# Two-layer cross-attention with experts: a third query buffer, keys loaded by halves of the heads, the maximum two heads ahead

### What does this kernel compute?

```python
x = x + attention(layernorm(x), ctx, ctx, wq0, wk0, wv0, wo0, mask)        # layer 0
x = x + experts_top2_of_8(layernorm(x), gate0, gate_up0, down0)
x = x + attention(layernorm(x), ctx, ctx, Wq, Wk, Wv, Wo, biases, mask)    # layer 1
x = x + experts_top8_of_64(layernorm(x), gate1, gate_up1, down1) + shared_expert(layernorm(x))

# attention: queries, keys and values by head, then
scores = einsum('bhqd,bhkd->bhqk', Q, K) / sqrt(16)
attn = softmax(where(mask, scores, low))
out = einsum('bhqk,bhkd->bhqd', attn, V) @ Wo
```

### Which lines change?

Queries are made two rows ahead instead of three, so that each layer has 11 phases (r = -2 to 8) instead of 12, and `q_stack` has three buffers. The keys are loaded in halves of 8 heads: the first half of the next unit as soon as this unit's heads 0 to 7 have been read, the second at the head of the phase. The scores for the maximum run two heads ahead of those for the exponential, and their split, transposes, copy and DMA into `q_stack` are inside the loop. The queries' loads move from ScalarE's queue to SyncE's, by halves, right behind their spills. The first scatter tile of a row moves to the end of the router's phase. In SBUF, the normalized front row and the remainders of the splits are written in place, and weights that were to lie in `fore` lie in the third query buffer (layer 1) and in the mask (layer 0).

```diff
-    EW_FORE = 12
-    EW = EW_FORE + 16
+    QS = 3
+    EW_FORE = 8
+    EW = EW_FORE + 20
-    Q_SPILLS = 3 * 16
+    Q_SPILLS = 6 * 16
+    LEAD = 2
-    PHASES = range(-3, B + 1)
+    PHASES = range(-2, B + 1)
-        q_stack = [sb(f"q_stack{j}", [P, H, T], BF16) for j in range(2)]
+        q_stack = [sb(f"q_stack{j}", [P, H, T], BF16) for j in range(QS)]
-        W0_FORE = 6
+        W0_FORE = 4
-            return [l * B + j if 0 <= j < B else None for j in (r + 1, r, r + 2, r + 3, r - 1)]
+            return [l * B + j if 0 <= j < B else None for j in (r + 1, r, r + 2, r + 2, r - 1)]
...
SyncE
+                def keys_in(dst, sem, u, half_):
+                    heads = slice(half_ * (H // 2), (half_ + 1) * (H // 2))
                     for g, slot in enumerate(K_PAIRS):
+                        sp.dma_start(dst[2 * DH * g:2 * DH * (g + 1), heads, :],
+                                     k_scratch[ds(u, 1), slot:slot + 2, :, heads, :]...).then_inc(sem, 16)
+                def queries_out_and_in(r, u_q, m):
+                    wait_apart(sp, z["q_split"], past("q_split", u_q * 2 + m + 1))
...
+                    for part in range(3):
+                        sp.dma_start(q_scratch[row_q % B, slot, :, heads, :]..., q_parts[:, part, m, :])...
+                    wait_apart(sp, z["q_spilled"], (u_q * 2 + m + 1) * (Q_SPILLS // 2) + 16)
+                    for g, slot in enumerate(Q_PAIRS):
+                        sp.dma_start(q_stack[row_q % QS][2 * DH * g:2 * DH * (g + 1), heads, :],
+                                     q_scratch[row_q % B, slot:slot + 2, :, heads, :]...)...
...
                     with sp.Fori(0, n) as i:
                         if row_a is not None:
-                            wait_apart(sp, z["k_spilled"], (own + 1) * K_SPILLS[l] + 16)
-                            load_keys(k_max, z["k_max_in"], r + 1, i)
+                            keys_in(k_max, z["k_max_in"], keys_unit(own_a), 1)
                         if row_b is not None:
-                            load_keys(k_exp, z["k_exp_in"], r, i)
+                            keys_in(k_exp, z["k_exp_in"], keys_unit(own_b), 1)
...
(context, x, front x, mask, v_now, then the spills of keys and values)
...
+                        if row_a is not None:
+                            wait_apart(sp, z["a_scores"], past("a_scores", u_a * UNITS + UNITS // 2 + 1))
+                            if row_k is not None:
+                                wait_apart(sp, z["k_spilled"], (own_k + 1) * K_SPILLS[l] + 16)
+                            keys_in(k_max, z["k_max_in"], keys_unit(own_a + 1), 0)
+                        if row_b is not None:
+                            wait_apart(sp, z["b_scores"], past("b_scores", u_b * UNITS + UNITS // 2 + 1))
+                            keys_in(k_exp, z["k_exp_in"], keys_unit(own_b + 1), 0)
                         if row_q is not None:
+                            for m in range(KD):
+                                queries_out_and_in(r, u_q, m)
...
GpSimd
                     if r == B:
-                        scatter(row_c - 1, range(0, 1))
+                        scatter(row_c - 1, range(1, 2))
                     scores(r)
                     if r >= 2:
-                        scatter(row_c - 1, range(1 if r == B else 0, TT))
-                scatter(l * B + B - 1, range(TT))
+                        scatter(row_c - 1, range(2 if r == B else 1, TT))
+                    if r >= 1:
+                        scatter(row_c, range(TT if r == B else 1))
...
TensorE
-                    for h in range(H):
-                        if row_a is not None:
+                    for h in range(-LEAD, H):
+                        if row_a is not None and h + LEAD < H:
                             for half_ in range(2):
-                                scores_for_maximum(base_a, mask_keys, h, half_)
-                        if row_b is not None:
+                                scores_for_maximum(own_a, base_a, mask_keys, h + LEAD, half_)
+                        if row_b is not None and h >= 0:
...
-                            if h < 2:
-                                keys(u_k, q_done, u_c, h)
-                            elif h < 4:
-                                values(u_k, h - 2)
+                            if h in (1, 2):
+                                keys(u_k, q_done, u_c, h - 1)
+                            elif h == 3:
+                                for t in range(KT):
+                                    values(u_k, t)
...
+                        if row_a is not None and h == H - 1:
+                            maximum_transposed(u_a)
...
ScalarE
+                def maximum_kept(u):
+                    wait_apart(act, z["max_rows"], u * 16 + 16)
+                    act.wait_ge(z["mT_ps"], u + 1)
+                    act.activation(mT[:, :], y_mT, ACT.Copy).then_inc(z["mT_kept"], 1)
+                    act.wait_ge(z["mT_kept"], past("mT_kept", u + 1))
+                    act.dma_start(q_stack[row_a % QS][ROW_MAX:ROW_END, :, :], mT[:, :]).then_inc(z["max_rows"], 16)
...
-                if row_k is not None:
-                    if row_b is not None:
-                        wait_apart(act, z["b_scores"], ...)
-                    wait_apart(act, z["q_spilled"], ...)
-                    queries_in(row_k, 0)
...
-                if row_k is not None:
-                    queries_in(row_k, 1)
...
VectorE
-                    for h in range(H):
-                        if row_a is not None:
-                            for v in (2 * h, 2 * h + 1):
+                    for h in range(-LEAD, H):
+                        if row_a is not None and h + LEAD < H:
+                            for v in (2 * (h + LEAD), 2 * (h + LEAD) + 1):
...
-                    if row_a is not None:
-                        maximum(st)
+                        if row_a is not None and h == H - LEAD:
+                            maximum(st)
```

More of the change, by code:

```diff
@@ L130, in build @@
         gate1 = sb("gate1", [P, KD, E1 + 1])
-        fore = sb("fore", [P, 12288])
+        fore = sb("fore", [P, 9728])
         x_front = fore[:, 0:1024].rearrange("p (t n) -> p t n", t=TT)
[L134 to L148, removed]
+        xnT_front = fore[:, 1024:2048].rearrange("p (k t) -> p k t", k=KD)
+        q_f = fore[:, 2048:3072].rearrange("p (m t) -> p m t", m=KD)
+        q_parts = fore[:, 3072:4608].bitcast(BF16).rearrange("p (a m t) -> p a m t", a=3, m=KD)
+        ctx_chunk = fore[:, 4608:5120].rearrange("p (k t) -> p k t", k=KD)
+        k_f = fore[:, 5120:5632].rearrange("p (m t) -> p m t", m=KD)
+        k_parts = fore[:, 5632:6400].bitcast(BF16).rearrange("p (a m t) -> p a m t", a=3, m=KD)
+        keym_i = fore[:, 6400:6656].bitcast(I32)
+        onT = fore[:, 6656:7680].rearrange("p (t k c) -> p t k c", t=TT, k=KD)
+        act1 = fore[:, 6656:8704].rearrange("p (k t) -> p k t", k=SHK)
+        mask_q = fore[:, 7680:9728].bitcast(BF16).rearrange("p (t s) -> p t s", t=TT)
+        down_s = fore[:, 8704:9728].rearrange("p (k n) -> p k n", k=SHK)
+        keym = fore[:, 6400:6656]
         key_rows = sb("key_rows", [P, CH], BF16)
@@ L453, in _ @@
                 sp.wait_ge(at[l]["k_spilled"], 16)
-            for name in ("v_spilled", "q_spilled"):
+            for name in ("v_spilled", "q_spilled", "max_rows"):
                 sp.dma_start(spare[:, 0:1], consts[0:1, 0:1]).then_inc(common[name], 16)
@@ L457, in _ @@
             sp.wait_ge(s["info_made"], 1)
+            for l in range(2):
+                if l:
+                    sp.wait_ge(s["table_filled"], (NT + 1) * 32 + 32)
+                past_rows = nc.s_assert_within(sp.snap(chunks(sp, l)[0] * B), B, B * NCH,
+                                               skip_runtime_bounds_check_because="chunks of all rows")
+                load(k_scratch[ds(past_rows, 1), :, :, 0:H // 2, :].rearrange("c a d h t -> (c a d) h t"),
+                     blank.bitcast(BF16).rearrange("p (h t) -> p h t", h=2)[0:4 * DH, 0:1, :].to_broadcast((4 * DH, H // 2, CH)),
+                     s["table_filled"])
+                load(key_scratch[ds(past_rows, 1), :, :].rearrange("c a t -> (c a) t"), blank.bitcast(BF16)[0:3, 0:CH],
+                     s["table_filled"])
             def rows(l):
@@ L465, in tokens, with keys_unit @@
                     return table[b % B * T:(b % B + 1) * T, :].rearrange("(t p) n -> p t n", p=P)
-                def load_keys(dst, sem, r, i):
+                def keys_unit(u):
+                    return nc.s_assert_within(sp.snap(u), 0, B * NCH, skip_runtime_bounds_check_because="chunks of all rows")
+                def keys_in(dst, sem, u, half_):
+                    heads = slice(half_ * (H // 2), (half_ + 1) * (H // 2))
                     for g, slot in enumerate(K_PAIRS):
-                        sp.dma_start(dst[2 * DH * g:2 * DH * (g + 1), :, :],
-                                     k_scratch[r, ds(i, 1), slot:slot + 2, :, :, :].rearrange("c a d h t -> (c a d) h t")
```

(91 more changed lines are left out.)

159 lines of the change are left out of this document (71 added, 88 removed).

### What does the profiler show before the change?

One profiled execution on the slowest core, in us unless ns is written; L12 is line 12 of the kernel. 1 busy time (PEld: TensorE's weight loads), 2 busy tenths in 40 slices (PEclk: granted clock), 3 DMA queues, 4 the chain that ended last, 5 costly groups with the idle time before them and its releaser, 6 DMA issues. The chain is left out here.

```text
span 1969.4 us, 28046 instructions
## 1 busy us (share of the span) xinstructions
PE 1385.0 (70%) x7187; PEld 848.2 (43%) x7230; DVE 887.3 (45%) x2548; ACT 653.9 (33%) x1214; POOL 701.9 (36%) x639
## 2 busy tenths in 40 slices
PE   0457778778778837888842569898898898528860
PEld 0223434434434326777631234544544453317650
DVE  7254555564555432233221557666566653303330
ACT  0213334334233413111111246556455456103220
POOL 0110102122121246444421211265466356575672
PEclk9878899898898968999976799999999899669995
DMA  3253532543462237655635542573655430209978
GB/s 102 64 134 87 140 95 80 131 110 107 119 198 63 72 109 203 165 129 126 170 75 139 133 112 61 140 212 110 160 127 164 99 107 1 94 15 274 279 118 171
DMA packets 153923, 246.01 MB, mean 125 GB/s; under 512 B 23725, under 2 KB 124251, under 8 KB 146618
## 3 DMA queue, kind: packets, MB, share of 16 engines
q1 hardware_dynamic: 98282, 143.44, 25.1%
q0 software_dynamic: 38176, 47.72, 13.0%
q10 hardware_dynamic: 17328, 53.26, 9.3%
HBM read 146.54 MB, written 136.86 MB: 144 GB/s over the span
## 5 line engine op out<-in xcount | busy, mean ns | idle before, releaser
L1451 DVE TENSOR_REDUCE mxu<-sc 128x2 f32<-128x512 f32 x512 | 330.2, 686 | 274.7 <-PE sc L764 265.7
L1167 ACT ACTIVATE work<-yy 128x512 f32<-128x512 f32 x512 | 279.2, 596 | 446.7 <-remote 180.9
L658 POOL DMA_INDIRECT slot_rows<-xw_row,slots x320 | 314.0, 981 | 115.6 <-issue 95.1
L764 PE MATMUL sc<-k_max,q_stack 96*128 96x256 bf16 (+1 forms) x1024 | 198.6, 290 | 72.1 <-DVE mxu L1451 29.0
L772 PE MATMUL yy<-q_stack,k_exp 102*128 102x512 bf16 x512 | 186.4, 402 | 25.7 <-DMA q_stack<-mT 14.8
L760 PE MATMUL sc<-fore,ident_b 128*128 x256 | 106.2, 415 | 111.8 <-DMA k_exp<-k_scratch 64.0
L764 PEld LDWEIGHTS sc<-k_max,q_stack 96*128 96x128 bf16 (+1 forms) x1024 | 96.8, 103 | 189.3 <-issue 79.2
L670 POOL MEMSET ot<- 128x2048 f32 x16 | 28.9, 1804 | 367.8 <-PE sc L1009 367.8
L685 POOL DMA_INDIRECT row_table<-work,idx x72 | 111.1, 1543 | 135.9 <-DVE work L1688 119.0
L1027 PE MATMUL sc<-work,fore 128*128 128x256 f32 x576 | 135.5, 390 | 3.3 <-issue 2.6
L786 PE MATMUL mm<-work,v_now 128*32 128x512 f32 x1024 | 134.3, 608 | 4.1 <-ACT work L1167 2.4
(11 more groups left out here) (245 smaller groups left out, 2270.8 us busy)
## 6 DMA issues: line engine op xcount, KB each, us to landing
q_stack<-q_scratch ACTq DMA_DIRECT2D x96, 256.0 KB, 8.1
q_scratch<-fore SPq DMA_DIRECT2D x48, 256.0 KB
k_max<-k_scratch SPq DMA_DIRECT2D x48, 256.0 KB, 4.0
k_exp<-k_scratch SPq DMA_DIRECT2D x48, 256.0 KB, 8.7
fore<-in_w SPq DMA_DIRECT2D x32, 384.0 KB, 5.6
slot_rows<-work ACTq DMA_DIRECT2D x8, 1284.0 KB, 6.1
work<-slot_rows SPq DMA_DIRECT2D x64, 160.5 KB, 3.9
work<-slot_rows SPq DMA_DIRECT2D x37, 265.0 KB, 3.2
```

The source lines that it names most:

```text
L658: pool.indirect_dma_start(out=slot_rows[l], out_offset=bass.IndirectOffsetOnAxis(ap=slots[b % 2][:, t, k:k + 1].bitcast(U32), axis=0), in_ ...
L764: last = pe.matmul(sc_a[v % 2][:, t, :], q_a[0:rows, h, columns], k_max[0:rows, h, :], start=bool(l), stop=bool(l) or t == 1)
L1167: act.activation(probs[:, h % RING, c, :], sc_b[c], ACT.Exp).then_inc(z["exp_done"], 1)
L1451: dve.tensor_reduce(mxu[:, 2 * (v % 2):2 * (v % 2) + 2, v // 2], sc_a[v % 2], AX.X, ALU.max).then_inc(z["a_read"], 1)
```

### How fast was the old version?

| | |
|---|---|
| time, median of 3 runs | 1976.82 us (1962.34 to 1977.47) |
| the profiled execution, its own time | 1971.23 us |
| its span in the trace | 1969.4 us |
| mean granted clock of TensorE | 0.876 of full speed |
| TensorE, busy | 1385.0 us (70%) |
| VectorE, busy | 887.3 us (45%) |
| ScalarE, busy | 653.9 us (33%) |
| GpSimd, busy | 701.9 us (36%) |
| maxima on VectorE (L1451), 512 of 686 ns | 330.2 us |
| indirect scatters on GpSimd (L658), 320 of 981 ns | 314.0 us |

### What happened to the run time?

The edit saved 4.7% of the run time.

| | before | after |
|---|---|---|
| median of 4 runs, us | 1977.14 (1962.34 to 1982.17) | 1881.41 (1879.23 to 1884.35) |
| span of the profiled execution, us | 1969.4 | 1878.5 |
| mean granted clock of TensorE | 0.876 | 0.891 |
| TensorE busy, us | 1385.0 (70%) | 1388.5 (74%) |

The ratio is 0.9529, with a 95% interval of 0.9476 to 0.9581: 4.7% faster, at nearly the same busy time of TensorE. The forecast was 1840 us with a range of 1785 to 1905. So the time lies in the range, and the gain, 96 us, is seven tenths of the 137 us that were forecast.

A forecast was written before the change was run, and what follows sets the result against it. The prediction took TensorE's waits at phase heads, mainly for keys, and the filling phases as the time to win. Savings of 57 + 23 + 10 + 50 + 10 = 150 us, with 137 kept, gave 1840 us, range 1785 to 1905.

The forecast's parts named there:

- Layer 0's waits for the keys: Heads of six steady phases of layer 0: loading half the keys ahead takes off about 57 us of TensorE's waits.
- One filling phase fewer in each layer: Start of each layer: one filling phase less, queries' DRAM round trip exposed instead of the keys'; 25 us a layer, 50 in all.
- The queries' round trip in the steady phases: Between queries' split and next phase: 11 us exposed in each of 16 phases would lose 176 us, giving 2003; mostly covered expected.
- The scatters at the end: End of layer 1: GpSimd scatters 48 blocks in a row instead of 56, at 1.28 us each, saving 10 us.
- The start of layer 1: Start of layer 1: loading half of the keys ahead also cures the 23.2 us of waits there.
- The row of the maximum inside the loop: Layer 1's steady phases: bringing the maximum's row in inside the loop saves its waits of 10.1 us.
- The 13 us kept back for all losses: Whole kernel: of 150 us summed, 137 kept, for VectorE's maxima, query loads queued behind waits and layer 1's little idle time.

### Why was the prediction right in its time and wrong in some of its steps?

The kernel got 4.7% faster, 1977.1 to 1881.4 us, and the main cause is that the first half of the keys is loaded ahead of their phase: with both key buffers loaded whole at the head of a phase again, the changed kernel took 1953.2 us, 71.8 more. Without the lead of the maximum the same undoing cost 74.2 us (1859.9 to 1934.1). That figure holds inside this change, whose SyncE queue puts query loads as well as spills ahead of such key loads; the prefetch alone, added to the kernel before, was not tried. It was forecast at 57 us in layer 0 and 23 at the start of layer 1.

- **Layer 0's waits for the keys, forecast at 57 us: right, and a little small.** The seven phases from the second on went from 483.7 to 421.6 us, 62.1 less. Four phases with waits of 8.1 to 10.9 us became 10.2 to 13.1 us shorter. In the one with the wait of 10.85 us, 12.6 shorter, the granted clock had fallen to 0.50 (1.2 GHz) in the wait and stayed there for the first 8 us of work after it, which is the likely reason; but with the keys loaded whole again in the changed kernel, four waits of 5.4 to 7.5 us cost only 0.2 to 0.4 us more than their length, and two of 7.1 and 17.0 us less than it. The next two phases, with waits of 10.3 and 9.2 us, became only 5.6 and 3.3 us shorter. In the first of them the last row's queries are made now, which before stood one phase earlier; the second is not explained. That the array runs at 1.2 GHz after it has been idle and at 2.4 when it is kept busy is what the Trainium skill says, in "TensorE: Matmul & The Clock Gate", Part 1: The HAM clock gate; the trace agrees (0.50 behind the wait of 10.85 us, 1.00 throughout in one phase without it).
- **One filling phase fewer in each layer, forecast at 50 us (an estimate), with the queries' round trip through DRAM exposed in the place of the keys': right.** From TensorE's first matmul to the first scores of layer 0 it is 57.0 us after 79.1, and from the end of layer 0's experts to the first scores of layer 1 56.5 after 80.8: 46.6 us in both. The wait before the first scores of layer 0 is 17.8 us after 18.0, and the profile still names the maximum's keys; but SyncE issued their load at 94.3 us, behind the queries' spills and loads (80.1 to 93.2), with the keys' own spills issued by 75.0. So the queries' round trip is in that wait, by way of the queue.
- **The queries' round trip in the steady phases, feared as the way to a slower kernel: it did not happen.** TensorE waited for the queries' loads twice in the whole kernel, 4.7 us together, both times while a layer filled.
- **The scatters at the end, forecast at 10 us: right, a little less.** From the last phase's transposes to the end of the scatters it was 94.8 us before and 86.6 after, 8.1 less. The experts behind them took 2.8 us more, which no run explained.
- **The start of layer 1, where loading half of the keys ahead was forecast to save the two waits of 23 us: wrong, 5 us.** The phase with a wait of 13.6 us became 9.2 us shorter. In the stretch with the wait of 9.6 us, waits of 4.9 us for the first half of the keys and 3.3 us for queries took its place, and it got 4.1 us longer (86.5 and 90.6 us from the first scores on).
- **The row of the maximum inside the loop, forecast to save 10.1 us in layer 1: this is the step that failed most.** Those waits did go, but the five steady phases got 23.7 us longer, 364.1 to 387.8. The forecast read the change as one that takes waits away there. The scores for the maximum run two heads ahead, so six units of them (a unit is half a head) stand in front of a phase's first exponential, paced by VectorE reductions of 687 ns; the first scores for the exponential came 6.8 us or more after the phase's head, later than with the waits for the row before (2.4 to 6.5). Around that head the granted clock fell to 0.50 (1.2 GHz) in some phases as well; the longest of them, 80.6 us, had 0.89 in the mean. With no lead the kernel took 1859.9 us, 21.5 less than the change, its first such scores came at 2.8 to 3.7 us, and layer 1's five phases took 363.8 us. With the lead in layer 0 alone it took 1864.1, and those phases 363.2. The transposes of the row inside the loop are enough in layer 1, as no wait for the row is left there with no lead either; the lead buys nothing there. But 363.8 us is as long as before, so the forecast 10.1 us weren't gained without the lead either: the split of the maximum inside the loop brought waits of 3.5 us of its own, and the fourth of the five phases now makes the last row's queries, which before stood one phase earlier (with no lead it is 2.6 us longer than before, with the lead 8.6). The 13 us kept back for all losses were too few for this one. The keys' matmuls one head later also play a part: back where they were, layer 1's five phases took 8.3 us less, but the whole kernel 1876.7 us, which is not clearly less than the change.
- **The prologue, not in the forecast at all.** The third query buffer needs its rows 96 to 127 filled, 8.5 us on VectorE ahead of the masks for which TensorE waits (first matmul at 42.6 us, before 34.1). With that fill on GpSimd the first matmul was at 34.06 us and the kernel took 1874.1 us, 7.3 less, which the spread of the runs does not pin down closer.

The sum was 150 us, less 13. Counted from the trace, the losses are 23.7 us in layer 1's phases, 8.5 in the prologue, 4.1 in layer 1's start and 2.8 in the experts at the end, 39 us, three times what was kept back; the gains come to 130. The time fell into the range because the range was 120 us wide, with its upper edge 65 us above the forecast; that is luck as far as the losses go, since of the two largest the one in layer 1's phases had been forecast as a gain and the prologue's stood nowhere.

How much of layer 1's loss is order and how much is clock can only be estimated from phases at one clock: at 0.98 the order costs 2.9 us of a phase, and phases at 0.94 and 0.89 are another 2.6 and 4.0 longer. No run held the clock fixed.

### What carries over to other kernels?

When an engine stands still at the head of each phase for a load, and the buffer can't be doubled, load half of it as soon as that half has been read: here that was worth 72 us, inside this change. But a stage that runs ahead needs a consumer with time to spare just there. Ask which engine paces the units that now stand in front of the critical one, and try the lead by itself in each layer. And look at the prologue when a buffer is added: what fills it may stand on the path to the first matmul. When a pipeline is made shorter by a phase, its work moves into a phase that stays: here the last row's queries.

### What did the runs show of the hardware?

- A VectorE memset of 32 x 8192 bf16 is recorded at 6.88 us, but the next one starts 8.54 us after it. The Trainium skill, "VectorE: DVE Perf Modes", Zero memsets can be issued as uint32 (trn2), says that a memset takes one cycle an element whatever the type; at the 0.96 GHz that the Trainium skill gives for VectorE in "Trainium Kernel Development and Optimization", NeuronCore Architecture, this makes 8.53 us, an estimate; the trace's distance of the starts, 8.54 us, agrees. The record alone is too short.
- The same fill on GpSimd is recorded at 6.92 us; the spans that the profile gives for GpSimd are rough.

```profile
1.14 6.92 POOL L659 MEMSET q_stack<- 32x8192 bf16 x1
```

- TensorE's clock fell between layer 1's phases without any wait for a DMA. In the last 4 us before one head TensorE is busy for 1.91 us, with a wait of 2.09 us for VectorE in it, it waits 1.05 us more behind the transposes, and in the slice from 4 to 8 us behind the head, the first line below, it is granted 0.50 (1.2 GHz). In that phase it fell a second time, 28 us behind the head (second line, 0.55). With no lead it fell too, at the head of the first and the third of the five steady phases, but was back in the second slice and did not fall again in those phases; the last two lines are the head of the third. In the second phase every slice was granted 1.00.

```profile
1227.80:1231.80 4.00, 3.33 (x11) 1.06 (x12) 3.59 (x6) 0.28 (x1) 0.43 (x1) 0.50 0.85 270
...
1251.80:1255.80 4.00, 3.26 (x13) 2.16 (x14) 3.17 (x6) 3.83 (x8) 3.05 (x4) 0.55 0.58 145
```

```profile
1305.00:1309.00 4.00, 4.00 (x21) 3.47 (x22) 2.75 (x9) 1.28 (x1) 0.93 (x1) 0.59 0.39 133
1309.00:1313.00 4.00, 4.00 (x25) 3.24 (x24) 2.58 (x4) 3.04 (x6) 0.88 (x1) 0.99 0.90 261
```
